# A gated delta rule layer: levels 32 and 64 of the triangular inverse move into the next period, the chunk products get separate banks, waits between periods get finer, and the causal mask goes into the decay's minimum

### What does this kernel compute?

```python
# per sequence and key head: q, k, v are a projection of h, a causal convolution of 4 taps and silu
q, k = rmsnorm(q) * HD ** -0.5, rmsnorm(k) * HD ** -0.5        # and q * HD ** -0.5 again
g = cumsum(g, within a chunk)
decay = where(tril, exp(g[:, None] - g[None, :]), 0)
M = where(strict_tril, (k_beta @ k.T) * decay, 0)
T = inverse(I + M)                                              # unit lower triangular
v_c, k_cumdecay = T @ v_beta, T @ (k_beta * exp(g)[:, None])
for i in chunks:                                                # one after the other
    attn = (q[i] @ k[i].T) * decay[i]
    v_new = v_c[i] - k_cumdecay[i] @ state
    out[i] = (q[i] * exp(g[i])[:, None]) @ state + attn @ v_new
    state = state * exp(g_last) + (k[i] * exp(g_last - g[i])[:, None]).T @ v_new
out = norm_w * rmsnorm(out) * silu(z)                           # then the output projection
```

### What was edited?

`X` and `M` of levels 32 and 64 (`X.2`, `M.2`, `X.3`, `M.3`) move from the end of their period to the head of the next one, where they count as stage B, and all four engines get new orders. Buffers that now live longer become separate (`TTw` in place of `vT`, `XF` in place of `raw`, squares in `att` in place of `N16`); `TT` is needed once instead of twice. In the chunk step the k product stays in bank `bk`, the q product goes to bank `bo`, the state product to the second half of `bk` with a semaphore of its own, and `Bb` no longer waits for ScalarE's `t1`. Waits on `half_done` become waits on the step that last used the buffer. The sums of q's squares use the shared banks. GpSimd's `affine_select` over the decay goes: VectorE's minimum with 0 becomes a minimum with a mask of 0 and -1e30.

```diff
+def in_b(s):
+    return s[0] in STAGE_B or (s[0] in ("X", "M") and s[1] > 1)
...
     "pe":
-        "Ba.0 P.k Bb.0 P.q Bc.0 Ba.1 R.0 R.1 Bb.1 Z.0 Bc.1 P.v0 Ba.2 S.q K.0 K.1 Bb.2 Z.1 Bc.2 KK.0 Ba.3 KK.1 KK.2 "
-        "Bb.3 KK.3 Bc.3 P.v1 Ba.4 V.0 V.1 Bb.4 V.2 Bc.4 Z.2 V.3 Ba.5 O.0 Bb.5 Z.3 Bc.5 O.1 Ba.6 Bb.6 X.1.0 Bc.6 "
-        "X.1.1 Ba.7 M.1.0 Y.0.1 Bb.7 X.2.0 M.1.1 Bc.7 Y.0.0 X.2.1 M.2.0 O.2 O.3 X.3.0 M.2.1 Y.1.1 X.3.1 M.3.0 Y.1.0 "
-        "M.3.1",
+        "X.2.0 P.k P.q X.2.1 M.2.0 Ba.0 R.0 R.1 P.v0 X.3.0 M.2.1 Z.0 S.0 S.1 X.3.1 M.3.0 K.0 Bb.0 K.1 Bc.0 KK.0 "
+        "Ba.1 Bb.1 KK.1 Bc.1 Ba.2 KK.2 Bb.2 KK.3 Bc.2 P.v1 Ba.3 Z.1 Bb.3 Z.2 Bc.3 M.3.1 Ba.4 V.0 V.1 Bb.4 V.2 Bc.4 "
+        "V.3 O.0 Z.3 Ba.5 Bb.5 Bc.5 O.1 Ba.6 Bb.6 Y.0.0 Bc.6 X.1.0 Ba.7 X.1.1 Bb.7 M.1.0 Bc.7 O.2 Y.0.1 O.3 M.1.1 "
+        "Y.1.0 Y.1.1",
...
     "dve":
-        "Ba.0 decay conv.k Bc.0 Ba.1 conv.q Be.0 Bc.1 norm_k Ba.2 conv.v0 cols Bc.2 KK.0 Ba.3 KK.1 S.q KK.2 KK.3 "
-        "Be.1 Be.2 Bc.3 conv.v1 Ba.4 D Bc.4 Ba.5 Be.3 Be.4 Bc.5 Ba.6 X.1.0 Bc.6 Ba.7 X.1.1 Be.5 M.1.0 X.2.0 Be.6 "
-        "Bc.7 M.1.1 Y.0.0 Y.0.1 Be.7 X.2.1 M.2.0 X.3.0 M.2.1 Y.1.1 X.3.1 Y.1.0",
+        "X.2.0 decay conv.k X.2.1 conv.q M.2.0 Ba.0 X.3.0 norm_k M.2.1 S.0 S.1 conv.v0 Bc.0 cols Ba.1 X.3.1 KK.0 "
+        "Bc.1 Be.0 Ba.2 KK.1 KK.2 KK.3 Bc.2 Be.1 Ba.3 conv.v1 Bc.3 Ba.4 D Be.2 Bc.4 Ba.5 Be.3 Be.4 Bc.5 Ba.6 Bc.6 "
+        "X.1.0 Ba.7 Be.5 Y.0.0 X.1.1 Bc.7 M.1.0 Be.6 Y.0.1 Be.7 M.1.1 Y.1.0 Y.1.1",
...
                     elif kind == "Ba":
                         c = s[1]
                         pe.wait_ge(s_supd, h.B(8, c + 1))
-                        mm(bk[:, 0:256], qk[b][:, 1, c * CH:(c + 1) * CH], S[:], start=True, stop=True)
-                        mm(bk[:, 256:512], qk[b][:, 0, c * CH:(c + 1) * CH], S[:], start=True,
+                        mm(bk[:, 0:256], qk[b][:, 1, c * CH:(c + 1) * CH], S[:], start=True,
                            stop=True).then_inc(s_afull, 1)
+                        pe.wait_ge(s_o, h.B(8, c + 1))
+                        mm(bo[:, 0:256], qk[b][:, 0, c * CH:(c + 1) * CH], S[:], start=True,
+                           stop=True).then_inc(s_qfull, 1)
                     elif kind == "Bb":
                         c = s[1]
                         pe.wait_ge(s_r, h.B(8, c + 1))
-                        pe.wait_ge(s_bkfree, h.B(8, c + 2))
...
                     elif kind == "Bc":
                         c = s[1]
                         pe.wait_ge(s_y, h.B(8, c + 1))
-                        if c:
-                            pe.wait_ge(s_o, h.B(8, c))
                         if c < NCH - 1:
-                            mm(bo[:, 256:512], ktok[b][:, c, :], yl[:], start=True, stop=True)
+                            mm(bk[:, 256:512], ktok[b][:, c, :], yl[:], start=True, stop=True).then_inc(s_sfull, 1)
+                        pe.wait_ge(s_t1, h.B(8, c + 1))
...
                     elif kind == "gates":
                         act.wait_ge(ld_gb, h.A(16, 16))
                         act.wait_ge(ld_w[a], h.loads_a(48))
                         if h.later:
-                            act.wait_ge(half_done["dve"], h.before())
+                            act.wait_ge(s_supd, h.B(8, 1))
...
                     elif kind == "decay":
-                        dve.wait_ge(s_exp, h.A(4, 1))
+                        dve.wait_ge(s_exp, h.A(2, 1))
                         for u in range(UNITS):
-                            ins = v.tensor_scalar(gb[:, u, :], gb[:, u, :], col[a][:, 0, u:u + 1], 0.0, ALU.subtract,
-                                                  ALU.min)
+                            ins = v.scalar_tensor_tensor(gb[:, u, :], gb[:, u, :], col[a][:, 0, u:u + 1], causal[:],
+                                                         ALU.subtract, ALU.min)
...
-                    elif kind == "decay":
-                        for g in range(NG):
-                            pool.wait_ge(s_exp, h.A(4, 3 + g))
-                            t = gb[:, g * GU:(g + 1) * GU, :]
-                            waited_alone(pool)
-                            g_.affine_select(out=t, in_=t, compare_op=ALU.is_ge, fill=0.0, base=0,
-                                             pattern=[[0, GU], [1, P]], channel_multiplier=-1).then_inc(s_dec, 1)
```

More of the change, by code:

```diff
@@ L60 @@
 NBLK = TOK // BLK
+FAR = -1.0e30
 TILES = ["k", "q", "v0", "v1"]
@@ L115, in __init__ @@
         self.per_bank = sum(len(bank_fills(s)) for s in half_order("pe")) // 2
-        self.bank_base = sum(len(bank_fills(s)) for s in half_order("pe") if s[0] not in STAGE_B) // 2
+        self.bank_base = sum(len(bank_fills(s)) for s in half_order("pe") if not in_b(s)) // 2
     def steps(self, engine):
-        return [s for s in half_order(engine) if (self.bb if s[0] in STAGE_B else self.a)]
+        return [s for s in half_order(engine) if (self.bb if in_b(s) else self.a)]
     def A(self, per, k):
@@ L127, in B, with level @@
         return self.r * (2 * per) + (self.b * per + k)
+    def level(self, l):
+        return self.A if l == 1 else self.B
     def before(self):
@@ L485, in build @@
         s_r = sem("r_ready")
-        s_bkfree = sem("qs_scaled")
+        s_qfull = sem("qs_products")
+        s_t1 = sem("qs_scaled")
+        s_sfull = sem("state_products")
         s_bfull = sem("w_products")
@@ L501, in build @@
             vs = [sb2(f"vs{i}", [P, NCH, RATIO, HD]) for i in range(2)]
-            TT = [sb2(f"TT{i}", [P, UNITS, P]) for i in range(2)]
+            TT = sb2("TT", [P, UNITS, P])
             att = [sb2(f"att{i}", [P, UNITS, P]) for i in range(2)]
@@ L685, in step @@
                     elif kind == "S":
+                        ps, done = fill(h, s)
                         pe.wait_ge(s_sqr, h.A(2, 2))
[L687 to L690, removed]
+                        for c in range(4 * s[1], 4 * s[1] + 4):
+                            last = mm(ps[:, c:c + 1], sqr[a][1][:, c * CH:(c + 1) * CH], ones[:], start=True,
                                       stop=True)
-                        last.then_inc(s_qsum, 1)
+                        last.then_inc(done, 1)
                     elif kind == "K":
@@ L726, in step @@
                         _, l, g = s
+                        count = h.level(l)
                         x = (l - 1) * NG + g
                         if l == 1:
[L729 to L732, removed]
+                            pe.wait_ge(s_nl, count(4, 2 * g + 2))
+                            pe.wait_ge(s_t16, count(128, 128))
                         else:
-                            pe.wait_ge(s_tev, h.A(NT_EV, 2 * x - 3))
+                            pe.wait_ge(s_tev, count(NT_EV, 2 * x - 3))
                         size = SIZES[l - 1]
@@ L738, in step @@
                             if k == 2 and l > 1:
-                                pe.wait_ge(s_tlo, h.A(NLO, 2 * x - 3))
+                                pe.wait_ge(s_tlo, count(NLO, 2 * x - 3))
                             for u in range(GU):
@@ L745, in step @@
                         _, l, g = s
+                        count = h.level(l)
                         x = (l - 1) * NG + g
-                        pe.wait_ge(s_xh, h.A(NX, x + 1))
+                        pe.wait_ge(s_xh, count(NX, x + 1))
                         if x == 0:
[L749 to L754, removed]
+                            pe.wait_ge(s_tt16, count(128, 128))
+                        else:
+                            pe.wait_ge(s_tlo, count(NLO, min(2 * x, NLO)))
+                        if x == NX - 1:
+                            pe.wait_ge(s_tev, count(NT_EV, 2 * x - 1))
                         size = SIZES[l - 1]
@@ L772, in step @@
                             product(half, 1, 0, 1)
-                        pe.wait_ge(s_xl, h.A(NX, x + 1))
+                        pe.wait_ge(s_xl, count(NX, x + 1))
                         for half in halves:
@@ L880, in step @@
                             t = gb[:, g * GU:(g + 1) * GU, :]
-                            nc.scalar.activation(t, t, ACT.Exp).then_inc(s_exp, 1)
+                            nc.scalar.activation(t, t, ACT.Exp).then_inc(s_dec, 1)
                     elif kind == "R":
@@ L890, in step @@
                                 act.wait_ge(free[h.bank(f)], h.nth(f))
-                            nc.scalar.activation(sqr[0], ktok[a][:].rearrange("p c d -> p (c d)"),
+                            nc.scalar.activation(sqr[a][0], ktok[a][:].rearrange("p c d -> p (c d)"),
                                                  ACT.Square).then_inc(s_sqr, 1)
@@ L931, in step @@
                             for i, (ps, t) in enumerate(((ta, T16), (tb, TT16))):
-                                act.wait_ge(s_tfull, h.A(NT_EV, 2 * x + i + 1))
+                                act.wait_ge(s_tfull, count(NT_EV, 2 * x + i + 1))
                                 nc.scalar.activation(blocks(t, size, g, 0, i), split(ps), ACT.Copy,
@@ L935, in step @@
                         else:
```

(29 more changed lines are left out.)

104 lines of the change are left out of this document (55 added, 49 removed), and 8 rows, old and new, of the table ORDER.

### What does the profiler show before the change?

One profiled execution on the slowest core, in us unless ns is written; L12 is line 12 of the kernel. 1 busy time (PEld: TensorE's weight loads), 2 busy tenths in 40 slices (PEclk: granted clock), 3 DMA queues, 4 the chain that ended last, 5 costly groups with the idle time before them and its releaser, 6 DMA issues. The chain is left out here.

```text
span 3617.8 us, 67688 instructions
## 1 busy us (share of the span) xinstructions
PE 2923.6 (81%) x22030; PEld 2034.4 (56%) x22030; DVE 2377.9 (66%) x5171; ACT 1902.1 (53%) x4529; POOL 1299.6 (36%) x1606
## 2 busy tenths in 40 slices
PE   5578788888887878787887878888888788767999
PEld 4356565656665656565665656565666566644343
DVE  3577777767677767676776777776767677533222
ACT  1366565656665656566665656665666566520110
POOL 0244344434444444444443434443444444300000
PEclk7699999999999999899998999998999999878999
DMA  1211111111111111111111111111111111120000
GB/s 50 66 44 44 33 44 41 42 43 43 37 42 41 44 44 44 44 43 44 32 44 44 44 38 44 36 43 41 43 39 42 38 44 38 20 88 0 6 6 12
DMA packets 461875, 142.28 MB, mean 39 GB/s; under 512 B 360089, under 2 KB 443289, under 8 KB 456628
## 3 DMA queue, kind: packets, MB, share of 16 engines
q1 hardware_dynamic: 461492, 137.43, 15.8%
HBM read 92.54 MB, written 44.83 MB: 38 GB/s over the span
## 5 line engine op out<-in xcount | busy, mean ns | idle before, releaser
L682 PE MATMUL pp<-hT,wq 128*128 128x512 f32 x1024 | 497.5, 626 | 21.8 <-DVE XI L1207 16.0
L1285 POOL TENSOR_SCALAR ff<-oss,rq 128x2 f32<-128x2 f32 x256 | 93.4, 365 | 814.4 <-ACT t L966 802.6
L1263 POOL TENSOR_TENSOR XI<-raw,XI 128x512 f16<-128x512 f32 x192 | 222.1, 1157 | 395.5 <-ACT XI L922 393.5
L682 PEld LDWEIGHTS pp<-hT,wq 128*128 128x128 f32 x1024 | 196.0, 201 | 243.1 <-issue 185.1
L779 PE MATMUL bk<-S,qk 128*128 128x256 f32 x512 | 187.4, 450 | 165.5 <-DVE S L1157 106.4
L1148 DVE SCALAR_TENSOR_TENSOR R<-bk,neg,vs 128x128 f32<-128x128 f32 x512 | 155.4, 345 | 250.3 <-PE bk L780 245.5
L790 PE MATMUL bk<-R,TT 128*128 128x128 f32 x1024 | 203.6, 331 | 111.5 <-ACT t L950 109.3
L950 ACT ACTIVATE t<-bk,eg 128x128 f32<-128x128 f32 x512 | 159.0, 361 | 223.3 <-DVE R L1148 223.3
L790 PEld LDWEIGHTS bk<-R,TT 128*128 128x128 f32 x1024 | 170.0, 229 | 186.8 <-DVE R L1148 86.0
L859 ACT ACTIVATE raw<-pp 128x512 f32<-128x512 f32 x256 | 148.7, 593 | 237.3 <-PE pp L682 237.2
L1177 DVE SCALAR_TENSOR_TENSOR on<-o,ff,zs 128x128 f32<-128x128 f32 x512 | 197.3, 431 | 114.6 <-POOL ff L1291 95.7
(11 more groups left out here) (213 smaller groups left out, 7002.2 us busy)
## 6 DMA issues: line engine op xcount, KB each, us to landing
gb<-gate_rows SPq DMA_DIRECT2D x32, 1024.0 KB, 5.2
n_rows<-gb SPq DMA_DIRECT2D x128, 256.0 KB, 2.3
wq<-in_wqkv SPq DMA_DIRECT2D x32, 512.0 KB, 3.2
wz<-in_wz SPq DMA_DIRECT2D x32, 256.0 KB, 3.2
wo<-in_wo SPq DMA_DIRECT2D x32, 256.0 KB, 4.1
block_inverses<-WH SPq DMA_DIRECT2D x64, 128.0 KB, 1.8
NB<-n_rows SPq DMA_DIRECT2D x32, 128.0 KB, 3.1
Tw<-block_inverses SPq DMA_DIRECT2D x256, 16.0 KB, 2.8
```

What stands on the lines that cost most here:

```text
L682: last = mm(ps[:], wq[a][:, kt, co:co + HD], hT[:, kt, at:at + BLK], start=(kt == 0), stop=(kt == KT - 1))
L1263: g_.tensor_tensor(blocks(XI[l - 1], size, 0, 1, 0), XF[g].rearrange("p u (q e) -> p u q e", e=size), blocks(XI[l - 1], size, 0, 0, 0), AL ...
```

### How fast was the old version?

| | |
|---|---|
| time, median of 3 runs | 3624.95 us (3616.29 to 3628.59) |
| profiled execution's own time | 3619.31 us |
| its span | 3617.8 us |
| granted TensorE clock, mean | 0.908 |
| TensorE matmuls busy | 2923.6 us, 81% |
| VectorE busy | 2377.9 us, 66% |
| ScalarE busy | 1902.1 us, 53% |
| GpSimd busy | 1299.6 us, 36% |

### Faster or slower?

Slower: a run takes 0.92% more time than it did.

The changed kernel takes 3652.86 us (median of 17 runs, 3629.01 to 3680.65) against 3619.57 us before; the ratio is 1.0092 with a 95% interval of 1.0073 to 1.0110. It is slower by 0.9%, where 3,430 us were predicted.

A forecast was written before the change was run, and what follows sets the result against it. TensorE was taken to bound the 31 overlapped middle-stage periods; 82 us of waits saved per 1,000, less new costs, left about 65, some 195 us over 3,000. Forecast 3,430 us, between 3,340 and 3,550 us.

The forecast's parts named there:

- the amount of TensorE work does not change: Overlapped periods of the middle stage: TensorE's work stays the same, with some 17 us of its idleness at stake per period.
- The banks: Chunk step: separate banks remove the 34.8 us wait for ScalarE; an earlier state signal saves 17 of 34.1 us, per 1,000.
- The wait of v's transposes: TensorE's wait for v's convolution, 61.1 us per 1,000: spreading levels 32 and 64 and later chunks differently saves half, 30 us.
- The levels at the head: Head of a period: levels mix with decay and convolutions on VectorE and delay the first inverse product, costing 15 us per 1,000.
- The strongest way to the other side: First inverse product at about 25 us, eight 9 us chunk steps behind: period 97 us, kernel about 3,720 us; slower had chance 0.15.
- The mask: VectorE's minimum: 160 operations go from 279 to about 341 ns, 10 us of VectorE, not the bound, against GpSimd passes removed.

### Why was the prediction wrong?

**The main cause.** The kernel became slower (3652.9 against 3619.6 us, ratio 1.0092) because the move of levels 32 and 64, with its orders and the new place of the sums of q's squares, costs about 151 us, which is more than the 119 us that the separate chunk banks give. The first number is the changed kernel against the same kernel with the move and the place of the sums undone (3502.3 us); the second is the kernel before (3622.2 us on the same chip) against the one with the chunk banks alone (3503.6 us). The loss is nearly all TensorE's clock. Over the periods of the attention its matmuls take 2456.8 us in the changed kernel and 2321.6 us without the move and the place of the sums, 542.3 and 269.5 us of that at half clock. If time at half clock counts half, both do the same work, 2185.6 and 2186.8 us, and TensorE's idle time differs by 11 us only. And with 13 unread products in each period put where TensorE paused, and no order or wait changed, the changed kernel took 3519.5 us, 133.3 us less, and the time at half clock fell from 645 to 222 us. That is below the 375 us of the kernel without the move, so part of the 133.3 us is clock that the move had not taken: by the share of the time at half clock (270 of 423 us) the move's part is an estimate of 85 us. So the records account for nearly all of the loss as matmuls at half clock, and the run with the pauses filled shows some 85 us of it by a change.

**The step that failed: "the amount of TensorE work does not change", read as if its time did not change either.** The instructions and the work stayed, but not their time. The prediction summed waits of TensorE and put a change of its clock at nothing, without a reason. Yet TensorE was idle less (175.5 us per 1,000 after 186.2) and busy longer: 2998.9 us instead of 2923.6 for the same 22,030 matmuls, and 2848.3 us without the move and the place of the sums. Before the change the levels filled the end of a period with matmuls. After it, with the levels gone, TensorE waits there 2.77 us for the last normed output; it waits 2.68 us ahead of chunk step 5, where the state update stands behind the block inverse on VectorE, and 1.5 us on the mean at the head for silu of k. Behind the wait of 2.68 us a pair of products that takes 0.60 and 0.59 us took 1.22 and 1.06 us, at a granted clock of 0.83 in the stretch. Of the chip's two levels, 1.2 and 2.4 GHz, the records show the lower one for 645 us where 375 us were spent without the move. With unread work in the pauses the granted clock of the stretch was 1.00 instead of 0.83. The Trainium skill states the rule behind it, in "TensorE: Matmul & The Clock Gate", section "Part 1: The HAM clock gate": the throttled state is the default, and activity releases it. By that rule the trace agrees.

Between the changed kernel and the one with its pauses filled, TensorE's own matmuls became 197.4 us shorter and the profiled span 139.1 us; the difference went into waits and the extra products. The Trainium skill, in "TensorE: Matmul & The Clock Gate", section "Terms", puts the penalty of a lowered clock at the time spent there times the missing share of the clock. For 423 us at half that is an estimate of 212 us: near to what the matmuls lost, and more than the kernel did.

**The banks: near in size, in part by luck.** Of some 155 us counted for the inverse product's wait for ScalarE and half of the wait for the state, 119 us came with the banks alone. The first wait vanished, as predicted; the second did not halve but grew from 34.1 to 43.8 us per 1,000. Of the 112.7 us between the profiled spans only 44.5 us are less idle time; 68.2 us are matmuls that became shorter, with 352 us at half clock instead of 495. So the clock that the prediction left out also gave most of the gain that it had counted as waits.

**The wait of v's transposes: moved, not gained.** The prediction took half of its 61.1 us as gain of the new order. That wait is gone, but new ones of 26.7 (the last normed output), 15.2 (silu of k) and 13.2 us (the low part of level 32) stand in its place, and the waits at the loop's turn and for ScalarE's copy of the inverse product grew from 19.8 to 35.0 and from 14.4 to 29.7 us per 1,000.

**The levels at the head: priced at 15 us per 1,000, some 45 us in all; the move with the place of the sums costs 151.** The levels ahead of the first inverse product move its start from 4.0 to 28.7 us of the period, and all eight chunk steps then lie in one stretch with the block inverse's preparation. The first product of level 16 starts at 76.1 us instead of 65.1, while the rest of the period behind it shrinks by only 5.5 us. With the pauses filled it starts at 72.5 us: a third of the 11 us went with the clock.

**The strongest way to the other side named the right place, but its sum comes near by luck.** It had the first inverse product at 25 us and eight steps of 9 us behind it, a period of 97 us and 3,720 us. Measured are 28.7 us, 7.1 us a step (49.7 us from the first inverse product to the eighth, over 7) and a mean period of 97.7 us. Eight such steps end at some 85.5 us, so about 12 us of the period lie behind them, and with the first inverse product 7.3 us earlier, at 21.4 us, the period became longer and not shorter. The base was too low: 94 us is the shorter kind of period, 97.3 and 93.6 us alternate, so the mean before was 95.5 us.

**The mask: right.** 345 ns an operation against the 341 ns of the nearest row; alone it made the kernel 0.2% faster (0.9966 to 0.9994). That this comes from GpSimd's pass, which went with it, is argued and not shown. Finer waits, mask and buffers together changed nothing beside the banks (3502.3 against 3503.6 us).

**What stays open.** In two other orders of the head the kernel became much slower: with the products of k that lead to the inverse put first 3865.5 us (the transposes of the normed k 1.4 us earlier, the first inverse product 6.7 us later), with the levels first 3843.6 us (the first inverse product 7.3 us earlier, the transposes of k 7.9 us later). Both speak for the later of the two chains as what level 16 follows. Their time at half clock grew too, to 864 and 751 us, but most of their loss against the changed kernel is waiting: TensorE's idle time over the periods is 667.9 and 680.0 us against 538.0. A kernel without the move and with its pauses filled was not run, so what the move costs at equal clock is not known; with its pauses filled the changed kernel was as fast as the kernel without the move (ratios 0.9688 and 0.9678 to the kernel before), at less time at half clock. The sums' own share of the 151 us is not settled either: with the levels in their own period their new place cost 86.5 us (3588.8 against 3502.3 us), and with the move kept, taken out of the shared banks and put behind the transposes of k, they made it slower still (3705.4 us).

### What carries over to other kernels?

Sum the waits of the busiest engine only together with its granted clock: a change that empties a dense stretch of TensorE can turn a few short waits into matmuls at half rate, and the busy time of the same instructions tells it at once (2998.9 us in the changed kernel against 2848.3 us without the move). When it does, unread products in exactly those waits are a cheap test, and must stand in the wait: with five of the thirteen one chunk step too early, where TensorE did not wait, the kernel took 3655.5 us, no less than without them, though its time at half clock fell from 645 to 444 us. Moving a piece of a chain into the next period gains only if the head of that period has room; read when the later chain starts, not how much the tail loses.

### What did the runs show of the hardware?

Waits of 1.3 to 2.8 us, in a kernel in which TensorE is busy four fifths of the time, went with stretches at half clock: 645 us over 31 periods, granted 0.90 in the window from 1,000 to 2,000 us. Their number counted for more than their length: without the move one wait of some 6.1 us in each period was followed by 7.8 us at half clock, with it waits of 1.3, 2.7 and 2.7 us were followed by 5.4, 6.2 and 4.0 us. 13 extra products a period brought the granted clock in the window to 0.97 and the kernel from 3652.9 to 3519.5 us: added work made it 3.6% faster.
